# Local transformer on eight cores: a two-tile floor, and one more chunk of W1 in split form

## The chip, the cores and the metric

The kernel runs on one Trainium2 chip, on all 8 of its cores. The metric is the device time in microseconds (us) of the slowest core, for one launch of the program.

## The reference

For each of four batches of 128 rows and 512 columns, x first goes through a cross-attention with a context of 2048 rows and through a causal attention. Their result goes through six layers of a local transformer, each an attention and a gated feed-forward part (FFN). What matters here is a layer's arithmetic:

```python
q = l2norm(q) * qs                       # per head of 64 columns; k alike
q = q * cos * scale + rotate_half(q) * sin * scale
...
hg = xn @ W1 + b1                        # xn: the normed rows, 512 columns
a, gate = jnp.split(hg, 2, -1)           # 1365 columns each
return a * jax.nn.gelu(gate, approximate=False) @ W2 + b2
```

l2norm divides by the larger of the norm and 1e-12. The kernel raises the sum of squares, floored at 1e-24, to the power -0.5.

## The kernel before

**Cores.** Each batch goes to two cores. They repeat its work up to the last product and work out half of its columns each.

**Chunks.** The weights of the local transformer are loaded in chunks of one megabyte (512 rows by 512 columns; fewer for the third gate and value), 17 to a layer: 0 to 5 are k0, q0, k1, q1, v0, v1 (`("qkv", ...)` in `CHUNKS`, line 932), 6 and 7 are Wo, 8 to 13 are gate 0, value 0, gate 1, value 1, gate 2, value 2 of W1, and 14 to 16 are W2. Chunk 9 is thus value 0, the first value's chunk. Chunk c of layer l has the number g = 17 l + c. There are 12 slots (`SLOTS`), used in turn. SyncE issues each load (`load`, line 1166) once the product of the chunk 12 before it is done. So the load of chunk 9 waits for the product of chunk 14 of the layer before, the first part of W2.

**Two kinds of product.** `products` (L1596) takes a chunk as fp32: four matmuls of 128x512, each of which the profile shows as two records. `split_products` (L1612 to L1623) works with a rounded high part and the rest: per 128 rows a matmul of the high parts (L1622), one of the chunk's low part (L1623) and one of the rows' low part (L1612), twelve in all. Which chunks are split is said by `W1_SPLIT` and `is_split` (lines 995 to 1001): in layer 0 only 10 to 13; later 0 to 5 and 10 to 13. The high part of half a chunk is a cast on ScalarE (`high`, L1284), the low part a subtraction on VectorE that overwrites the chunk in its slot (`low`, L1483). The high parts have seven places of their own, used in turn (`high_slot`).

**The order of the work.** It is written out by hand in tables, one for each engine and part of a layer: `ATTENTION_PE`, `FFN_PE`, `ATTENTION_ACT`, `FFN_ACT`, `ATTENTION_DVE`, `FFN_DVE` and `ATTENTION_POOL` (lines 907 to 931). An entry such as `("high", 1, 0, 1)` is the cast of the second half of chunk 0 of the next layer. Each engine works its table strictly in order.

**The start of an attention.** TensorE turns the rows x (L1643, L1645), ScalarE casts them to their high part (L1234), VectorE subtracts for the low part (L1396). Then come the products k0, q0, k1 and q1. For each of these four, r = 0 to 3:

- ScalarE copies the rows out (`rows`, L1243) and squares them (L1245).
- GpSimd multiplies the copy by the sine table (`sines`, L1356).
- VectorE multiplies it by the cosine table (`straight`, L1409), sums the squares of each head (`sums`, L1425), floors the sums (`floor`, L1431) and adds the sines to the cosines (`rotate`, L1440 and L1441, which wait for `sines`).
- GpSimd raises the floored sums to the power -0.5 (`power`, L1364).

VectorE multiplies the keys by that (`scale`, L1420). In the middle of the product q1 TensorE turns the first queries and keys (`("turn", 0)`, L1691). It waits there for the rotation of q0 and the scaled keys. The scores follow (L1705), their maxima on VectorE (`max`, L1446), the exponentials on ScalarE (L1262), their division (L1465) and the turn of the probabilities (L1714).

**The FFN.** TensorE keeps busy with twelve products of constants (`keep_clock`, L1585) while the rows are normed, turns them (L1766), and then works in the order of `FFN_PE`. Each W1 product begins with a row of biases (L1634). `normed_high_part` (L1326) and `normed_low_part` (L1535) make the two parts of the normed rows.

## Time and profile before

| | |
|---|---|
| Time, median of 2 runs | 635.53 us (635.35 to 635.72) |
| Time of the profiled execution | 636.04 us |
| Span of its slowest core, core 7 | 634.3 us |
| Spans of the eight cores | 614.1, 616.7, 632.0, 632.9, 633.1, 633.2, 632.4, 634.3 us |
| Mean granted clock of cores 0 and 1, and of 2 to 7 | 0.951, and 0.903 to 0.904 |
| PE (TensorE matmul) busy | 609.7 us (96%) |
| DVE (VectorE) busy | 402.5 us (63%) |
| ACT (ScalarE) busy | 307.2 us (48%) |
| POOL (GpSimd) busy | 105.6 us (17%) |
| Mean DMA rate | 176 GB/s |

The span goes from the first to the last instruction on a core; the time is that of the whole execution. Times inside the trace are counted from the start of the span. PEclk is the granted TensorE clock as a share of 2.4 GHz. Matmuls are pipelined and their ends are modelled, so the price of a product is read from the distance between starts. All rows of the section below are of core 7.

### The profile page before, as it was taken

The numbers are of one execution on the slowest core, as the hardware profiler recorded it, in microseconds if no ns is written. First come the engines' busy times: TensorE is split into PE (matmuls) and PEld (weight loads), VectorE is DVE, ScalarE is ACT, GpSimd is POOL, SyncE is SP. The second block draws the span as 40 slices with busy tenths as digits, with TensorE's granted clock in tenths as the row PEclk, the third lists the DMA queues.
The fourth block names the chain that finished last, engine by engine and source line by source line (L and its number), as shares of the span: only waits on it lengthen the run. The fifth ranks groups of instructions, "written<-read, shape, count | busy, mean of one in ns | idle before, by whom it ended". The sixth has DMA issues, their size and how long they took to land.

```text
span 634.3 us, 9900 instructions; the slowest of 8 cores (614.1 to 634.3 us)
## 1 busy us (share of the span) xinstructions
PE 609.7 (96%) x3833; PEld 451.8 (71%) x3833; DVE 402.5 (63%) x604; ACT 307.2 (48%) x591; POOL 105.6 (17%) x104
## 2 busy tenths in 40 slices
PE   7999989999998999999999999999999999999997
PEld 4777668888674465787767887597758876687757
DVE  3477776556333756557665587686867687768751
ACT  4333225554121275534756357563766466745721
POOL 2310000000002800007200081005400270008010
PEclk9888888888899888888888899999999999999999
DMA  7341006221713894699448984589838994698000
GB/s 199 106 111 66 1 10 187 74 68 55 213 67 88 262 314 161 200 309 261 163 132 229 316 273 150 168 283 302 279 132 256 328 291 169 219 299 261 20 0 9
DMA packets 65849, 111.50 MB, mean 176 GB/s; under 512 B 6202, under 2 KB 18094, under 8 KB 65804
## 3 DMA queue, kind: packets, MB, share of 16 engines
q1 hardware_dynamic: 65804, 110.88, 56.6%
q8 instruction: 31, 0.51, 0.3%
q14 instruction: 14, 0.11, 0.1%
HBM read 110.74 MB, written 0.13 MB: 175 GB/s over the span
## 4 chain that ended last, share of the span: by engine, by line
PE 55%; ACT 5%; issue 4%; SPq 2%; DMA 2%; DVE 1%; POOL 0%; DVEq 0%; POOLq 0%; ACTq 0%
PE proj L1596 16%; PE proj L1622 8%; PE proj L1612 7%; PE proj L1623 7%; PE score L1596 4%; ACT prob L1262 3%; PE proj L1585 2%; PE score L1705 2%; DMA chunk<-in_L_ffn_W_dram 2%; PE turnb L1691 1%; PE turnb L1727 1%; PE turnb L1714 1%; PE proj L1634 1%; PE turnb L1805 1%; SPq L1202 1%
## 5 line engine op out<-in xcount | busy, mean ns | idle before, releaser
L1483 DVE TENSOR_TENSOR ring_raw_as<-ring_raw,ring_hi 128x1024 fp32r<-128x1024 f32 (+1 forms) x64 | 69.1, 1130 | 1.4 <-ACT ring_hi L1284 1.4
L1356 POOL TENSOR_TENSOR turned_half<-straight,cur_tab 128x512 f32<-128x512 f32 x24 | 34.9, 1454 | 188.1 <-ACT straight L1243 188.0
L1284 ACT CAST ring_hi<-ring_raw 128x1024 fp32r<-128x1024 f32 (+1 forms) x64 | 59.0, 979 | 0.0
L1622 PE MATMUL proj<-ring_hi,x_hi 128*128 128x512 f32 x120 | 50.7, 422 | 0.2
L1483 DVE TENSOR_TENSOR chunk_low<-chunk,ring_hi 128x1024 fp32r<-128x1024 f32 (+1 forms) x44 | 48.8, 1153 | 1.2 <-ACT ring_hi L1284 1.2
L1596 PE MATMUL proj<-ring_raw,xt 128*128 128x512 f32 x96 | 48.3, 652 | 1.2 <-DVE xt L1386 1.1
L1612 PE MATMUL proj<-ring_hi,x_lo 128*128 128x512 f32 x120 | 47.1, 406 | 0.0
L527 DVE TENSOR_REDUCE partmax<-score_a 128x4 f32<-128x2048 f32 x16 | 36.7, 2292 | 12.8 <-PE score_a L738 12.8
L1364 POOL TENSOR_TENSOR rnorm<-ss,minus_half 128x8 f32<-128x8 f32 x24 | 44.4, 1848 | 2.6
L438 ACT ACTIVATE prob_a<-score_a 128x1024 f32<-128x1024 f32 x32 | 32.8, 1025 | 24.5 <-PE score_a L780 23.8
L1284 ACT CAST ring_hi<-chunk 128x1024 fp32r<-128x1024 f32 (+1 forms) x44 | 41.7, 999 | 5.0 <-DMA chunk<-in_L_ffn_W_dram 5.0
L1262 ACT ACTIVATE prob<-score,negmax,rnorm 128x128 f32<-128x128 f32 x96 | 42.4, 463 | 3.4 <-DVE negmax L1454 3.4
L563 DVE TENSOR_TENSOR ring_hi_as<-ring_hi_as,prob_a 128x1024 f32<-128x1024 f32 x24 | 29.4, 1224 | 13.9 <-ACT prob_a L438 13.0
L1243 ACT COPY straight<-proj 128x512 f32<-128x512 f32 x24 | 14.1, 586 | 46.5 <-PE proj L1612 31.7
L1596 PEld LDWEIGHTS proj<-ring_raw,xt 128*128 128x128 f32 x96 | 19.1, 206 | 23.4 <-issue 22.4
L1529 DVE TENSOR_TENSOR prob<-proj,straight 128x512 f32<-128x512 f32 (+1 forms) x18 | 11.4, 633 | 37.6 <-issue 21.8
L1622 PE MATMUL proj<-ring_hi,normed_hi 128*128 128x512 f32 (+1 forms) x96 | 35.2, 367 | 0.0
L1612 PE MATMUL proj<-ring_hi,normed_lo 128*128 128x512 f32 (+1 forms) x96 | 35.1, 366 | 0.0
L638 PE MATMUL unit_a<-ring_hi 128*128 128x512 f32 x64 | 29.5, 461 | 1.8 <-DVE ring_raw_as L506 1.1
L1622 PEld LDWEIGHTS proj<-ring_hi,x_hi 128*128 128x128 f32 x120 | 23.5, 196 | 8.9 <-issue 2.2
L1409 DVE TENSOR_TENSOR qkv_rows<-straight,cur_tab 128x512 f32<-128x512 f32 x24 | 16.5, 689 | 19.7 <-ACT straight L1243 15.1
L1310 ACT ACTIVATE straight<-proj 128x512 f32<-128x512 f32 (+1 forms) x18 | 9.9, 551 | 38.3 <-PE proj L1612 33.5
(240 smaller groups left out, 1401.6 us busy)
## 6 DMA issues: line engine op xcount, KB each, us to landing
ring_raw<-in_L_ffn_Wqkv_dram SPq DMA_DIRECT2D x24, 1024.0 KB, 6.4
ring_raw<-in_L_ffn_W_dram SPq DMA_DIRECT2D x18, 1024.0 KB, 9.6
chunk<-in_L_ffn_W_dram SPq DMA_DIRECT2D x16, 1024.0 KB, 9.8
chunk<-in_L_ffn_Wqkv_dram SPq DMA_DIRECT2D x12, 1024.0 KB, 5.8
ring_raw<-in_L_ffn_Wo_dram SPq DMA_DIRECT2D x6, 1024.0 KB, 8.2
chunk<-in_L_ffn_Wo_dram SPq DMA_DIRECT2D x6, 1024.0 KB, 8.5
ring_raw<-in_L_ffn_W_dram SPq DMA_DIRECT2D x8, 684.0 KB, 9.8
chunk<-in_L_ffn_W_dram SPq DMA_DIRECT2D x4, 684.0 KB, 4.9
```

The costliest lines, as they stand in the source:

```text
L438: nc.scalar.activation(probT[:, n % 4], score[:, at:at + 2], ACT.Exp).then_inc(p_ready, 1)
L527: nc.vector.tensor_reduce(partmax[:, g, :, c], score[:], AX.X, ALU.max).then_inc(partmax_ready, 1)
L638: nc.tensor.matmul(dst, lh, rh, start=first, stop=False)
L1262: ins = nc.scalar.activation(prob[:, a, n], score[:, n], ACT.Exp, bias=negmax[:, a, n:n + 1], scale=rnorm[:, 2 * a + 1, h:h + 1], accum_ou ...
L1284: nc.scalar.copy(high_slot(g)[at], raw[g % SLOTS][at]).then_inc(chunk_high.sem, 1)
L1356: nc.gpsimd.tensor_tensor(turned_half[:, r % 2].rearrange("p (h d) -> p h d", h=HALF), straight[:, r % 2].rearrange("p (h d) -> p h d", h= ...
L1364: nc.gpsimd.tensor_tensor(rnorm[:, r], ss[:, r], minus_half[:], ALU.pow).then_inc(rnorm_ready.sem, 1)
L1483: nc.vector.tensor_tensor(low_part[g % SLOTS][at], raw[g % SLOTS][at], high_slot(g)[at].bitcast(F32), ALU.subtract).then_inc(chunk_low.sem, 1)
L1596: ins = nc.tensor.matmul(dst, lhs(t)[r], raw[g % SLOTS][r, t, cols], start=first and t == 0, stop=last and t == count - 1)
L1612: ins = nc.tensor.matmul(dst, lo_lhs[:, k], hi[:, k, 0:n], start=False, stop=k == 3)
L1622: nc.tensor.matmul(dst, hi_lhs[:, t], hi[:, t, 0:n], start=first and t == 0, stop=False)
L1623: nc.tensor.matmul(dst, hi_lhs[:, t], lo[:, t, 0:n], start=False, stop=False)
```

## The change

The floor's instruction (`floor`) becomes a maximum of the sums and a tile `least` that holds 1e-24 everywhere. GpSimd fills that tile at the start; in layer 0 the first floor waits for it.

Chunk 9 is added to `W1_SPLIT`, except in layer 0, where its number is 9 itself. So in layers 1 to 5 its product has the split form. For this its two casts are put into ScalarE's table of the attention, the first ahead of `("rows", 0)` and the second ahead of `("rows", 1)`. Its two subtractions are put into VectorE's table, the first ahead of `("straight", 0)` and the second between `("floor", 1)` and `("rotate", 1)`. `high` and `low` do nothing for a chunk that isn't split. The number of split chunks in a layer goes from 10 to 11, so the places of the high parts are taken in another sequence.

```diff
--- before.py
+++ after.py
@@ -910,14 +910,14 @@
 FFN_PE = (("gate", 0), ("value", 0), ("gate", 1), ("turn", 0), ("value", 1), ("gate", 2), ("turn", 1), ("value", 2),
     ("out", 0), ("turn", 2), ("out", 1), ("out", 2))
 ATTENTION_TURNS = ("q0", "k0", "q1", "k1", "p0a", "p0b", "m0a", "m0b", "p1a", "p1b", "m1a", "m1b")
-ATTENTION_ACT = (("rows", 0), ("rows", 1), ("rows", 2), ("queries", 0), ("keys", 0), ("rows", 3), ("high", 0, 10, 0),
+ATTENTION_ACT = (("high", 0, 9, 0), ("rows", 0), ("high", 0, 9, 1), ("rows", 1), ("rows", 2), ("queries", 0), ("keys", 0), ("rows", 3), ("high", 0, 10, 0),
     ("high", 0, 10, 1), ("exp", 0, 0), ("exp", 0, 1), ("keys", 1), ("values", 0), ("probs", 0), ("mix", 0, 0),
     ("exp", 1, 0), ("exp", 1, 1), ("values", 1), ("probs", 1), ("high", 0, 11, 0), ("mix", 1, 0), ("high", 0, 11, 1), ("high", 0, 12, 0),
     ("high", 0, 12, 1), ("high", 0, 13, 0), ("high", 0, 13, 1))
 FFN_ACT = (("x_high",), ("high", 1, 0, 0), ("gelu", 0), ("high", 1, 0, 1), ("high", 1, 1, 0), ("high", 1, 1, 1), ("high", 1, 2, 0),
     ("gelu", 1), ("high", 1, 2, 1), ("hidden", 0), ("high", 1, 3, 0), ("high", 1, 3, 1), ("gelu", 2), ("hidden", 1),
     ("high", 1, 4, 0), ("high", 1, 4, 1), ("hidden", 2), ("high", 1, 5, 0), ("high", 1, 5, 1))
-ATTENTION_DVE = (("straight", 0), ("sums", 0), ("floor", 0), ("rotate", 0), ("straight", 1), ("sums", 1), ("floor", 1), ("rotate", 1), ("scale", 0),
+ATTENTION_DVE = (("low", 0, 9, 0), ("straight", 0), ("sums", 0), ("floor", 0), ("rotate", 0), ("straight", 1), ("sums", 1), ("floor", 1), ("low", 0, 9, 1), ("rotate", 1), ("scale", 0),
     ("straight", 2), ("sums", 2), ("floor", 2), ("rotate", 2), ("straight", 3), ("sums", 3), ("floor", 3), ("max", 0, 0), ("negate", 0, 0),
     ("max", 0, 1), ("negate", 0, 1), ("rotate", 3), ("scale", 1), ("invert", 0, 0), ("divide", 0, 0), ("queries", 1),
     ("invert", 0, 1), ("divide", 0, 1), ("probs", 0), ("max", 1, 0), ("negate", 1, 0), ("max", 1, 1), ("negate", 1, 1),
@@ -992,12 +992,12 @@
     raw, low_part = [by_piece(slot[0]) for slot in slots], [by_piece(slot[1]) for slot in slots]
     high_part = [by_piece(slot[0]) for slot in ring]
     HIGHS = len(high_part)
-    W1_SPLIT = (10, 11, 12, 13)
+    W1_SPLIT = (9, 10, 11, 12, 13)
 
 
     def is_split(g):
 
-        return g % NCH in W1_SPLIT or g >= NCH and g % NCH < C_WO
+        return g % NCH in W1_SPLIT and g != W1_SPLIT[0] or g >= NCH and g % NCH < C_WO
 
     def split_no(g):
 
@@ -1036,7 +1036,7 @@
     stats = sb("stats", [P, 12])
     meanvar = sb("meanvar", [P, 2])
     rstd, steady = sb("rstd", [P, 1]), sb("steady", [P, 1])
-    minus_half = sb("minus_half", [P, HALF])
+    minus_half, least = sb("minus_half", [P, HALF]), sb("least", [P, HALF])
     base_tab = sb("base_tab", [P, 4, DH])
     scales = sb("scales", [P, 2, DH])
     cur_tab = sb("cur_tab", [P, 4, DH])
@@ -1274,7 +1274,7 @@
             def high(ahead, c, half):
 
                 g = (l + ahead) * NCH + c
-                if g >= DEPTH * NCH:
+                if g >= DEPTH * NCH or not is_split(g):
                     return
                 act.wait_ge(slot_loaded[g % SLOTS], landed(g))
                 if split_no(g) >= HIGHS:
@@ -1335,7 +1335,8 @@
         nc.gpsimd.memset(by_row, 0.0).then_inc(consts_ready.sem, 1)
         nc.gpsimd.memset(bias_raw, 0.0).then_inc(consts_ready.sem, 1)
         nc.gpsimd.memset(minus_half[:], -0.5).then_inc(consts_ready.sem, 1)
-        pool.wait_ge(consts_ready.sem, 3)
+        nc.gpsimd.memset(least[:], 1e-24).then_inc(consts_ready.sem, 1)
+        pool.wait_ge(consts_ready.sem, 4)
         pool.wait_ge(tables_loaded.sem, 16)
 
         def tables(l):
@@ -1428,7 +1429,9 @@
             def floor(r):
 
                 dve.wait_ge(sums_ready.sem, sums_ready.at(l, r + 1))
-                nc.vector.tensor_scalar(ss[:, r], ss[:, r], 1e-24, None, ALU.max).then_inc(floored.sem, 1)
+                if (l, r) == (0, 0):
+                    dve.wait_ge(consts_ready.sem, 4)
+                nc.vector.tensor_tensor(ss[:, r], ss[:, r], least[:], ALU.max).then_inc(floored.sem, 1)
 
             def rotation(r):
 
@@ -1476,7 +1479,7 @@
             def low(ahead, c, half):
 
                 g = (l + ahead) * NCH + c
-                if g >= DEPTH * NCH:
+                if g >= DEPTH * NCH or not is_split(g):
                     return
                 dve.wait_ge(chunk_high.sem, 2 * split_no(g) + half + 1)
                 at = (slice(None), slice(2 * half, 2 * half + 2), slice(0, width(g)))
```

On ScalarE, at the start of layer 2's attention (`x_hi` is the high part of the turned rows, `straight` the copy of a product's rows, `prob` the place of their squares, `ring_hi` a high part), there stands before:

```order
L1234 CAST x_hi<-turnb 128x256 x2
L1243 COPY straight<-proj 128x512
L1245 ACTIVATE prob<-proj 128x512
L1243 COPY straight<-proj 128x512
L1245 ACTIVATE prob<-proj 128x512
L1243 COPY straight<-proj 128x512
L1245 ACTIVATE prob<-proj 128x512
L1224 COPY qT<-turnb 128x512
L1224 COPY keysT<-turnb 128x512
L1243 COPY straight<-proj 128x512
```

and now:

```order
L1234 CAST x_hi<-turnb 128x256 x2
L1284 CAST ring_hi<-chunk 128x1024
L1243 COPY straight<-proj 128x512
L1245 ACTIVATE prob<-proj 128x512
L1284 CAST ring_hi<-chunk 128x1024
L1243 COPY straight<-proj 128x512
L1245 ACTIVATE prob<-proj 128x512
L1243 COPY straight<-proj 128x512
L1245 ACTIVATE prob<-proj 128x512
L1224 COPY qT<-turnb 128x512
```

A cast of half a chunk stands ahead of the first copy of rows, another ahead of the second.

On VectorE, in layer 2's attention (`ss` are the sums of squares, `qkv_rows` the rotated rows, `turned_half` GpSimd's sines, `chunk_low` the low part), there stands before:

```order
L1396 TENSOR_TENSOR x_lo<-turnb,x_hi 128x256 x2
L1409 TENSOR_TENSOR qkv_rows<-straight,cur_tab 128x512
L1425 TENSOR_REDUCE ss<-prob 128x8
L1431 TENSOR_SCALAR ss<-ss 128x8
L1440 TENSOR_TENSOR qkv_rows<-qkv_rows,turned_half 128x8x32
L1441 TENSOR_TENSOR qkv_rows<-qkv_rows,turned_half 128x8x32
L1409 TENSOR_TENSOR qkv_rows<-straight,cur_tab 128x512
L1425 TENSOR_REDUCE ss<-prob 128x8
L1431 TENSOR_SCALAR ss<-ss 128x8
L1440 TENSOR_TENSOR qkv_rows<-qkv_rows,turned_half 128x8x32
L1441 TENSOR_TENSOR qkv_rows<-qkv_rows,turned_half 128x8x32
```

and now (the line numbers are those of the changed file):

```order
L1397 TENSOR_TENSOR x_lo<-turnb,x_hi 128x256 x2
L1486 TENSOR_TENSOR chunk_low<-chunk,ring_hi 128x1024
L1410 TENSOR_TENSOR qkv_rows<-straight,cur_tab 128x512
L1426 TENSOR_REDUCE ss<-prob 128x8
L1434 TENSOR_TENSOR ss<-ss,least 128x8
L1443 TENSOR_TENSOR qkv_rows<-qkv_rows,turned_half 128x8x32
L1444 TENSOR_TENSOR qkv_rows<-qkv_rows,turned_half 128x8x32
L1410 TENSOR_TENSOR qkv_rows<-straight,cur_tab 128x512
L1426 TENSOR_REDUCE ss<-prob 128x8
L1434 TENSOR_TENSOR ss<-ss,least 128x8
L1486 TENSOR_TENSOR chunk_low<-chunk,ring_hi 128x1024
L1443 TENSOR_TENSOR qkv_rows<-qkv_rows,turned_half 128x8x32
```

The subtractions of chunk 9 stand ahead of the first multiplication and between the second floor and its rotation, and the floors have two tensors as input.

On TensorE, in layer 1's FFN, the product of value 0 (`xt` are the normed rows in fp32, `normed_hi` and `normed_lo` their parts) and the bias row of gate 1 behind it are before:

```order
L1634 MATMUL proj<-bias_rows,chosen_rows 128x512
L1596 MATMUL proj<-ring_raw,xt 128x512 x4
L1634 MATMUL proj<-bias_rows,chosen_rows 128x512
L1622 MATMUL proj<-ring_hi,normed_hi 128x512
L1623 MATMUL proj<-ring_raw_as,normed_hi 128x512
```

and now:

```order
L1637 MATMUL proj<-bias_rows,chosen_rows 128x512
L1625 MATMUL proj<-ring_hi,normed_hi 128x512
L1626 MATMUL proj<-ring_raw_as,normed_hi 128x512
L1615 MATMUL proj<-ring_hi,normed_lo 128x512
L1625 MATMUL proj<-ring_hi,normed_hi 128x512
L1626 MATMUL proj<-ring_raw_as,normed_hi 128x512
L1615 MATMUL proj<-ring_hi,normed_lo 128x512
L1625 MATMUL proj<-ring_hi,normed_hi 128x512
```

The four fp32 matmuls (`x4`) are gone, and groups of three come in their place, four of them, of which the piece shows the first two and the start of the third.

## Rows read from the trace of the kernel before

**Rows 1.** Busy us (and instructions) of PE, PEld, DVE, ACT, POOL; PEclk, DMA share, GB/s
```profile
206.00:368.00 162.00, 158.53 (x689) 114.58 (x688) 101.01 (x164) 84.06 (x169) 31.44 (x27) 0.81 0.76 236
370.00:630.00 260.00, 254.20 (x1352) 191.52 (x1351) 184.92 (x303) 151.35 (x314) 58.34 (x48) 1.00 0.65 203
633.40:634.20 0.80, 0.00 (x0) 0.00 (x0) 0.00 (x0) 0.00 (x0) 0.00 (x0) 0.50 0.02 6
```

**Rows 2.** Bias rows ahead of the W1 products, layer 1, timeline of PE
```profile
331.92 0.92 PE L1634 MATMUL proj<-bias_rows,chosen_rows 100*128 100x512 f32 x1
...
336.38 0.92 PE L1634 MATMUL proj<-bias_rows,chosen_rows 100*128 100x512 f32 x1
...
340.72 0.53 PE L1634 MATMUL proj<-bias_rows,chosen_rows 100*128 100x512 f32 x1
...
344.23 0.35 PE L1634 MATMUL proj<-bias_rows,chosen_rows 100*128 100x342 f32 x1
```

**Rows 3.** The same bias rows in layer 3, timeline of PE
```profile
474.03 0.80 PE L1634 MATMUL proj<-bias_rows,chosen_rows 100*128 100x512 f32 x1
...
477.69 0.80 PE L1634 MATMUL proj<-bias_rows,chosen_rows 100*128 100x512 f32 x1
...
481.43 0.48 PE L1634 MATMUL proj<-bias_rows,chosen_rows 100*128 100x512 f32 x1
...
484.49 0.32 PE L1634 MATMUL proj<-bias_rows,chosen_rows 100*128 100x342 f32 x1
```

**Rows 4.** The first and second sines of layer 3's attention, timeline of POOL
```profile
435.39 1.80 POOL L1356 TENSOR_TENSOR turned_half<-straight,cur_tab 128x512 f32<-128x512 f32 x1 [34.90 <-ACT straight L1243]
...
439.19 1.29 POOL L1356 TENSOR_TENSOR turned_half<-straight,cur_tab 128x512 f32<-128x512 f32 x1
```

**Rows 5.** Layer 3's attention, timeline of DVE; last, the subtractions' group: busy, mean ns
```profile
435.34 0.69 DVE L1409 TENSOR_TENSOR qkv_rows<-straight,cur_tab 128x512 f32<-128x512 f32 x1 [1.98 <-ACT straight L1243]
...
439.41 1.11 DVE L1431 TENSOR_SCALAR ss<-ss 128x8 f32<-128x8 f32 x1
...
L1483 DVE TENSOR_TENSOR ring_raw_as<-ring_raw,ring_hi 128x1024 fp32r<-128x1024 f32 x42 | 49.5, 1218 | 1.4 <-ACT ring_hi L1284 1.4
```

**Rows 6.** Turns of queries and keys (L1691) and probabilities (L1714), layer 3, PE
```profile
441.41 1.25 PE L1691 MATMUL turnb<-ident,qkv_rows 128*128 128x128 f32 x8
...
449.75 1.03 PE L1691 MATMUL turnb<-ident,qkv_rows 128*128 128x128 f32 x8
...
452.00 1.24 PE L1714 MATMUL turnb<-ident,prob 128*128 128x128 f32 x8
```

**Rows 7.** Loads of W1 on the queue, issues of 353 to 360 us
```profile
L1182 SPq DMA_DIRECT2D chunk<-in_L_ffn_W_dram x2: 368/368/368, 353.7 to 358.3; - x2
...
DMA to landing us min/median/max: 6.6/6.6/6.6
```

**Rows 8.** Copies of k0's rows in layers 2, 3, 5, ACT; last, the casts' group
```profile
365.96 0.59 ACT L1243 COPY straight<-proj 128x512 f32<-128x512 f32 x1 [2.03 <-PE proj L1612]
...
434.72 0.59 ACT L1243 COPY straight<-proj 128x512 f32<-128x512 f32 x1 [1.82 <-PE proj L1612]
...
571.55 0.59 ACT L1243 COPY straight<-proj 128x512 f32<-128x512 f32 x1 [1.82 <-PE proj L1612]
...
L1284 ACT CAST ring_hi<-ring_raw 128x1024 fp32r<-128x1024 f32 x44 | 44.4, 1051 | 0.0
```

**Rows 9.** Loads of W1 on the queue, 424 to 436.5 us, then 561 to 564
```profile
L1182 SPq DMA_DIRECT2D ring_raw<-in_L_ffn_W_dram x4: 367/368/368, 424.2 to 434.6; - x4
...
DMA to landing us min/median/max: 10.9/12.0/13.2
...
L1182 SPq DMA_DIRECT2D chunk<-in_L_ffn_W_dram x1: 368/368/368, 561.1 to 561.1; - x1
...
DMA to landing us min/median/max: 10.1/10.1/10.1
```

**Rows 10.** The last products, timeline of PE: start us, us, engine, line
```profile
627.89 3.19 PE L1596 MATMUL proj<-ring_raw,hid 128*128 128x256 f32 x14
```

## The prediction

> **What bounds the kernel now.** I read the stretches of time first, for the clock and the busy engines. From 206 to 368 us TensorE is busy 158.5 of 162 us at a granted clock of 0.81, and from 370 to 630 it is busy 254.2 of 260 us at 1.00 [rows 1]. So almost every microsecond of the five layers with split weights is TensorE's, and the time changes in two ways only: its instruction stream gets shorter or longer, or it is kept waiting somewhere. Then I read its timeline around the first two products of W1 (what the change shortens), and after that the first eight microseconds of an attention on GpSimd, VectorE, ScalarE and the load queue, because that is where the two new casts and the two new subtractions go. I call layers 0 to 5; the change concerns 1 to 5.
>
> **The product of chunk 9 (three products instead of an fp32 one).** Each W1 product begins with a bias row, so the distance from one bias row to the next is the price of a product. At a clock of 0.81 the fp32 product of chunk 9 takes 336.38 - 331.92 = 4.46 us and a split product that follows a split one takes 344.23 - 340.72 = 3.51 [rows 2]. At full clock they take 477.69 - 474.03 = 3.66 and 484.49 - 481.43 = 3.06 [rows 3]. The change to split form costs a little extra once, behind the last fp32 product, and that extra only moves from chunk 10 to chunk 9. So the FFN gets shorter by 0.95 us in layer 1 and by 0.60 in each of layers 2 to 5: 0.95 + 4 x 0.60 = 3.35 us off TensorE. The normed rows' low part is wanted one product sooner; VectorE makes it while the first gate product runs, and I cost that at nothing (without that cover it would be up to 0.6 a layer).
>
> **The floor.** TENSOR_SCALAR on 8 elements took 1.11 us: it started at 439.41 and ended at 440.52, just after GpSimd's sines, which ran from 439.19 to 440.48 [rows 4, 5]. It is held until GpSimd's operation is over. As a maximum of two tiles it has a two-tensor form. A two-tensor operation with 512 elements took its 0.69 us although GpSimd's sines began 0.05 us behind it [rows 4, 5], so for 8 elements I take about 0.2, bounded by 0 and by 0.69. What this gives is little: the rotation behind the floor waits for the same sines, and GpSimd's power for the floor cannot begin before the sines are over either. Power starts 0.1 us sooner, and in the last of the four floors of a layer the row maxima start sooner, so that the exponentials do. Their next meeting with TensorE is the turn of the first probabilities, eight transposes in 1.24 us where eight that wait for nothing took 1.03 [rows 6]. That is 0.2 us a layer, 5 x 0.2 = 1.0 us off (bounds: 0, and 0.9 a layer, which is what the held floor costs at most).
>
> **The subtraction behind the second floor.** It is 1.22 us of VectorE [rows 5], it has two inputs in SBUF, and it falls on the second sines. The first sines of an attention start with such an operation beside them and take 1.80 us; the second run beside a reduction and the floor and take 1.29 [rows 4]. So 0.69 us of a two-input operation cost GpSimd 0.5, and 1.22 us should cost it its streaming part, about 1.0 (bounds: 0 if the slowdown has another cause, and 1.3, a whole operation). The rotation of the second rows waits for these sines, and the turn of queries and keys on TensorE waits for the rotation: it starts at 441.41, 0.9 us behind the sines' end, with no time to spare, and its eight transposes take 1.25 instead of 1.03 [rows 6]. So at full clock this microsecond goes on the path, less the 0.1 of the floor. At 0.81 the first six products leave TensorE later while GpSimd is no slower, so I take nothing for layer 1 (bound 1.0) and 0.9 for layer 2, in which the clock rises.
>
> **The cast that is now first on ScalarE.** It waits for chunk 9 to land, and behind it are queued the copies of k0's rows, the second cast, q0's rows and so on; VectorE's subtraction stands in front of the same rows there. Layer 2: of the chunks issued at 353.7 and 358.3 the later one (chunk 10) landed 6.6 us after its issue, at 364.9, so chunk 9, one megabyte ahead of it, was in about 3 us sooner, while k0's product was done at 365.96 [rows 7, 8]. With a cast of 1.05 us [rows 8] nothing is late. Layer 3, the first whole one at full clock: chunk 9 issued at 424.2, and with the middle landing of 12.0 us [rows 9] it is there at 436.2. The cast ends at 437.3, while k0's product was done at 434.72 [rows 8]. That is 2.6 us late. Layer 5: 561.1 + 10.1 + 1.05 = 572.25 against 571.55 [rows 8, 9], 0.7 late; layer 4 I take with the same 0.7. The 0.60 that the FFN ahead won makes TensorE arrive sooner but not the chunk, since the queue is then working off a backlog. So the waits are 2.6 + 0.6 = 3.2, 1.3 and 1.3 us: 5.8 in all. In these three layers the first subtraction also covers about 0.55 us of the first sines, by the ratio above. With the second subtraction, less the 0.1, that is 0.55 + 1.07 - 0.1 = 1.5 us for each, 4.5 in all.
>
> **The sum.** -3.35 (products) - 1.0 (exponentials sooner) + 0.9 (layer 2) + 4.5 (GpSimd held up, layers 3 to 5) + 5.8 (chunk 9 not there) = +6.85 us. The profiled execution has a span of 634.3 us and a time of 636.04; its span would be 641.2. The median of the runs shown, 635.53, lies 0.5 us below the profiled one, so I forecast 635.5 + 6.9 = 642.4 us, slower by 1.1%. A measurement of this kernel can tell about 2% from no change, 12.7 us here, and the forecast is inside.
>
> **A rule of the Trainium skill against the change.** The floor's rows show VectorE held by GpSimd, and the first sines' rows show GpSimd slowed by VectorE [rows 4, 5]. "SBUF — State Buffer", section "Who interferes with whom", says that a VectorE instruction with two SBUF inputs contends with a GpSimd one that reads SBUF, and its section "SBUF: two separate sides" that whoever starts first keeps the shared port pair for the whole instruction. By the rule the new floor, with both inputs in SBUF, is held just as the old one. The traces agree for the side that starts second at 435.39; none of them shows a two-input VectorE operation that starts while sines run. By the price taken above the sum is 642.4 us, by the rule it is rival 4's.
>
> **The rivals.**
> 1. The chunk is in time: it lands 8 to 9 us after its issue in every layer, or the backlog starts later because TensorE stands. Then the 5.8 and the 0.55 of each layer go, and the 0.9 and about 3 x 1.0 stay: -3.35 - 1.0 + 0.9 + 2.9 = -0.5, 635 us. For it speaks layer 2, against it the landings of 12.0 and 10.1.
> 2. The change does what it says: in time, and the subtraction doesn't slow the sines. -3.35 - 1.0 = -4.4, 631.2 us. Against it speak the 1.80 and 1.29.
> 3. The clock falls in the new waits. At the end the last products end at 631.1 and at 633.4 the granted clock is 0.50, the lower level of 1.2 GHz [rows 1, 10]. So an idle time of some 2.3 us can be enough. The new waits at the turn are 3.2 + 1.5 = 4.7 us in layer 3 and 2.8 in layers 4 and 5. Where that happens, a few us of products run at half speed; I price one at 2 us, three at 6: if the low clock lasts about as long as the idle time before it, half of 2.3 to 4.7 us is lost, and no row here tells how long it does last. It decides once a wait passes the 2.3; 644 to 648.5 us. With chunk 9 landing 13.2 us after its issue, the largest of the landings [rows 9], in layers 4 and 5 as well, it goes to 642.4 + 2 x 3 + 2 = 650.5, slower by over 2%. Against it: one core's idle end is all there is to judge by.
> 4. A GpSimd operation that has started holds VectorE's two-input ones. Then the floor wins nothing (+1.0), the second subtraction follows the sines instead of lying beside them (about as dear), and in layers 3 to 5 the sines slip in between the first subtraction and the multiplication of k0, which comes 1 us later: 642.4 + 1.0 + 3.0 = 646.4 us.
>
> Rival 4 is what the rule of the Trainium skill above would make of the change.
>
> **Chances.** The forecast 0.47 (alone 639 to 646), rival 1 0.18, rival 2 0.08, rival 3 0.17, rival 4 0.10. The range is 633.5 to 649.5: from just below rival 1 to the upper part of rival 3. Faster by over 2% 0.02, within 2% 0.88, slower by over 2% 0.10.
>
> **What would show it.** Right: in layers 3 to 5 ScalarE's first cast of the attention waits for the DMA of the chunk and k0's copy starts over 1 us behind its product; the second sines take some 2.3 us; TensorE waits over 2 us at the turn of queries and keys; the FFN is shorter by 0.6 from its first bias row to its third; the floors take 0.2. Wrong: no wait of that cast, sines of 1.3 us beside the subtraction, floors that still end with the sines, or a granted clock under 1.00 after 370 us.

## The result and the profile after

The changed kernel took 651.57 us (median of 13 executions, 646.27 to 669.85) where the kernel before took 635.56 (median of 10) on the same chip. The ratio is 1.0231 with a 95% interval of 1.0181 to 1.0280: slower by 1.8 to 2.8%, so slower for certain, but whether by over 2% is not settled. The forecast was 642.4 us and its range ended at 649.5. The profiled execution took 649.9 us against 636.04 before, 13.9 us more, and its slowest core, core 4, has a span of 648.1 us. Some executions of every kernel here, the one before included, had cores whose granted clock was lower than in the others; the ratios are of the executions without this, and beside them I compare cores of one execution and the time from one layer to the next. Up to 368 us the two profiled cores had nearly the same granted clock, 0.83 before and 0.84 now, so the 13.8 us between their spans do not come from there.

The page of the changed kernel, the chain that ended last:

```profile
PE 49%; DMA 7%; ACT 6%; DVE 4%; SPq 2%; issue 2%; DVEq 0%; ACTq 0%
```

The kernel before had TensorE busy for 96% of its span, and its chain was 55% PE, 5% ACT and 2% DMA. Now TensorE is busy for 94%, and loads have gone from 2 to 7% of the chain. The view of the waits says where TensorE stood, and for whom ScalarE did (core 4, 100 to 640 us: waited for, total, times, longest):

```profile
PE turnb L1694 <- DVE qkv_rows L1444: 12.1, 4, 5.0
...
ACT ring_hi L1284 <- DMA ring_raw<-in_L_ffn_W_dram: 6.8, 2, 3.8
ACT ring_hi L1284 <- DMA chunk<-in_L_ffn_W_dram: 5.8, 2, 4.8
```

The first line did not exist before: the turn of queries and keys started with nothing before it [rows 6]. Of the last line, 4.8 us are the first layer's cast of chunk 10, a wait that the kernel before had as well (experiment 11); the casts of chunk 9 waited 3.8, 3.0 and 1.0 us, in layers 3, 4 and 5. The turn's four waits, layer by layer, are 0.5 us in layer 2, 5.0 in layer 3, 4.3 in layer 4 and 2.3 in layer 5. This is how the one of layer 3 comes about. ScalarE's timeline, core 4 (start us, us, line, operation, and in brackets the idle time before it and who ended that):

```profile
436.10 1.05 ACT L1284 CAST ring_hi<-ring_raw 128x1024 fp32r<-128x1024 f32 x1 [3.79 <-DMA ring_raw<-in_L_ffn_W_dram]
437.05 0.58 ACT L1243 COPY straight<-proj 128x512 f32<-128x512 f32 x1
```

VectorE's, the same stretch:

```profile
437.18 1.23 DVE L1486 TENSOR_TENSOR ring_raw_as<-ring_raw,ring_hi 128x1024 fp32r<-128x1024 f32 x1 [4.42 <-ACT ring_hi L1284]
438.32 1.79 DVE L1410 TENSOR_TENSOR qkv_rows<-straight,cur_tab 128x512 f32<-128x512 f32 x1
...
440.74 0.17 DVE L1434 TENSOR_TENSOR ss<-ss,least 128x8 f32<-128x8 f32 x1
...
441.51 0.68 DVE L1410 TENSOR_TENSOR qkv_rows<-straight,cur_tab 128x512 f32<-128x512 f32 x1
...
442.82 1.18 DVE L1434 TENSOR_TENSOR ss<-ss,least 128x8 f32<-128x8 f32 x1
443.92 1.21 DVE L1486 TENSOR_TENSOR ring_raw_as<-ring_raw,ring_hi 128x1024 fp32r<-128x1024 f32 x1
445.06 0.42 DVE L1443 TENSOR_TENSOR qkv_rows<-qkv_rows,turned_half 128x256 f32<-128x256 f32 x1
```

GpSimd's:

```profile
437.71 1.85 POOL L1357 TENSOR_TENSOR turned_half<-straight,cur_tab 128x512 f32<-128x512 f32 x1 [36.81 <-ACT straight L1243]
440.99 1.77 POOL L1365 TENSOR_TENSOR rnorm<-ss,minus_half 128x8 f32<-128x8 f32 x1 [1.43 <-DVE ss L1434]
442.72 1.26 POOL L1357 TENSOR_TENSOR turned_half<-straight,cur_tab 128x512 f32<-128x512 f32 x1
444.08 2.55 POOL L1365 TENSOR_TENSOR rnorm<-ss,minus_half 128x8 f32<-128x8 f32 x1
```

And TensorE's:

```profile
437.72 0.39 PE L1615 MATMUL proj<-ring_hi,x_lo 128*128 128x512 f32 x1
437.94 0.39 PE L1625 MATMUL proj<-ring_hi,x_hi 128*128 128x512 f32 x1
...
445.87 1.74 PE L1694 MATMUL turnb<-ident,qkv_rows 128*128 128x128 f32 x8 [5.04 <-DVE qkv_rows L1444]
...
447.83 0.63 PE L1626 MATMUL proj<-ring_raw_as,x_hi 128*128 128x512 f32 x1
448.26 0.63 PE L1615 MATMUL proj<-ring_hi,x_lo 128*128 128x512 f32 x1
...
455.65 1.04 PE L1694 MATMUL turnb<-ident,qkv_rows 128*128 128x128 f32 x8
```

Read them together. The cast of chunk 9 waits 3.79 us for its load, until 436.10, and k0's copy behind it starts at 437.05, where before it started at 434.72 [rows 8]. The first subtraction stands in VectorE until 438.3, the sines start at 437.71, and the multiplication that follows takes 1.79 us instead of 0.69 [rows 5]: it ends only after the sines do (439.56). The second floor, in its new two-tile form, takes 1.18 us, as long as the old one's 1.11 beside the sines [rows 5], and ends with them. The second subtraction comes after it and takes 1.21 us. So the rotation begins at 445.06 and the turn at 445.87, 4.5 us later than before [rows 6]. Behind it the products start 0.43 us apart, where ahead of the wait they are 0.22 apart (437.72 and 437.94): that is the clock. From the first turn to the second it takes 9.78 us, against 8.34 before [rows 6]. The windows show the granted clock (start:end, length, busy PE, PEld, DVE, ACT, POOL, then PEclk, DMA share, GB/s):

```profile
446.20:449.50 3.30, 3.30 (x12) 2.74 (x11) 2.70 (x6) 1.18 (x2) 3.20 (x3) 0.50 0.28 108
450.00:517.00 67.00, 63.51 (x343) 49.36 (x341) 48.08 (x74) 42.35 (x83) 10.80 (x11) 1.00 0.72 229
518.00:524.60 6.60, 5.43 (x18) 3.69 (x18) 4.38 (x10) 1.96 (x4) 5.49 (x4) 0.50 0.46 176
...
593.00:596.20 3.20, 3.20 (x11) 1.67 (x11) 2.04 (x5) 1.48 (x4) 3.10 (x3) 0.50 0.03 8
```

0.50 is the lower level, 1.2 GHz. Before, the mean between 370 and 630 us was 1.00 [rows 1]; now a stretch at 0.50 comes with each of the three long waits. In layers 3 and 5 it sets in 0.3 and 1.4 us after the turn has started, in layer 4 while TensorE still waits.

The products did get shorter. The bias rows of layer 1 and of layer 3, those that stand ahead of chunk 9 and behind chunk 11:

```profile
332.48 0.92 PE L1637 MATMUL proj<-bias_rows,chosen_rows 100*128 100x512 f32 x1
...
343.74 0.35 PE L1637 MATMUL proj<-bias_rows,chosen_rows 100*128 100x342 f32 x1
...
479.74 0.79 PE L1637 MATMUL proj<-bias_rows,chosen_rows 100*128 100x512 f32 x1
...
489.52 0.32 PE L1637 MATMUL proj<-bias_rows,chosen_rows 100*128 100x342 f32 x1
```

In layer 1 these are 11.26 us against 12.31 [rows 2], in layer 3 9.78 against 10.46 [rows 3]: 1.05 and 0.68 us less.

**The sum closes within half a microsecond.** Waits at the turn 12.1 us; from the first turn to the second +1.44, +2.38 and +1.56 us in layers 3, 4 and 5, together 5.4 for the clock; products -1.05 - 4 x 0.68 = -3.8. That is +13.7, and the spans differ by 648.1 - 634.3 = 13.8. The sum leaves out that the first turn of layer 1 already stood 0.4 us later (295.74 against 295.31).

### The profile page after: what moved, and what is told of

Same layout as the page of the kernel before. It is cut to its first block, busy times and chain, and to the rows that moved or that the text cites. A ratio compares the mean times of both kernels' runs of the same rounds, so it can differ in the third digit from the quotient of the medians.

```text
span 648.1 us, 9977 instructions; the slowest of 8 cores (624.7 to 648.1 us)
## 1 busy us (share of the span) xinstructions
PE 612.3 (94%) x3853; PEld 459.3 (71%) x3853; DVE 414.0 (64%) x614; ACT 317.3 (49%) x601; POOL 110.9 (17%) x105
## 4 chain that ended last, share of the span: by engine, by line
PE 49%; DMA 7%; ACT 6%; DVE 4%; SPq 2%; issue 2%; DVEq 0%; ACTq 0%
PE proj L1599 12%; PE proj L1625 7%; PE proj L1626 7%; PE proj L1615 7%; ACT prob L1262 4%; DMA ring_raw<-in_L_ffn_W_dram 4%; DMA chunk<-in_L_ffn_W_dram 3%; PE score L1599 3%; PE proj L1588 3%; PE score L1708 2%; PE turnb L1694 2%; PE turnb L1730 2%; PE turnb L1717 1%; PE proj L1637 1%; DVE qkv_rows L1410 1%
## 5 line engine op out<-in xcount | busy, mean ns | idle before, releaser
L1486 DVE TENSOR_TENSOR ring_raw_as<-ring_raw,ring_hi 128x1024 fp32r<-128x1024 f32 (+1 forms) x70 | 76.4, 1137 | 10.0 <-ACT ring_hi L1284 10.0
L1284 ACT CAST ring_hi<-ring_raw 128x1024 fp32r<-128x1024 f32 (+1 forms) x70 | 65.4, 986 | 7.0 <-DMA ring_raw<-in_L_ffn_W_dram 6.8
L1486 DVE TENSOR_TENSOR chunk_low<-chunk,ring_hi 128x1024 fp32r<-128x1024 f32 (+1 forms) x48 | 53.7, 1159 | 3.4 <-ACT ring_hi L1284 3.4
L1284 ACT CAST ring_hi<-chunk 128x1024 fp32r<-128x1024 f32 (+1 forms) x48 | 45.9, 1004 | 5.8 <-DMA chunk<-in_L_ffn_W_dram 5.8
L1365 POOL TENSOR_TENSOR rnorm<-ss,minus_half 128x8 f32<-128x8 f32 x24 | 47.1, 1964 | 6.4 <-DVE ss L1434 4.3
L1625 PE MATMUL proj<-ring_hi,normed_hi 128*128 128x512 f32 (+1 forms) x116 | 43.2, 373 | 0.0
L1615 PE MATMUL proj<-ring_hi,normed_lo 128*128 128x512 f32 (+1 forms) x116 | 43.1, 372 | 0.0
L563 DVE TENSOR_TENSOR ring_hi_as<-ring_hi_as,prob_a 128x1024 f32<-128x1024 f32 x24 | 29.4, 1224 | 13.9 <-ACT prob_a L438 13.0
L1599 PE MATMUL proj<-ring_raw,xt 128*128 128x512 f32 x72 | 36.5, 657 | 1.2 <-DVE xt L1387 1.1
L1626 PE MATMUL proj<-ring_raw_as,x_hi 128*128 128x512 f32 x72 | 29.2, 406 | 0.0
L1410 DVE TENSOR_TENSOR qkv_rows<-straight,cur_tab 128x512 f32<-128x512 f32 x24 | 19.8, 824 | 13.6 <-ACT straight L1243 9.8
L640 PE MATMUL unit_a<-ring_hi,ring_raw_as 128*128 128x512 f32 x64 | 27.4, 427 | 0.0
```

Of the source, the lines that this page charges most:

```text
L1284: nc.scalar.copy(high_slot(g)[at], raw[g % SLOTS][at]).then_inc(chunk_high.sem, 1)
L1365: nc.gpsimd.tensor_tensor(rnorm[:, r], ss[:, r], minus_half[:], ALU.pow).then_inc(rnorm_ready.sem, 1)
L1486: nc.vector.tensor_tensor(low_part[g % SLOTS][at], raw[g % SLOTS][at], high_slot(g)[at].bitcast(F32), ALU.subtract).then_inc(chunk_low.sem, 1)
L1599: ins = nc.tensor.matmul(dst, lhs(t)[r], raw[g % SLOTS][r, t, cols], start=first and t == 0, stop=last and t == count - 1)
L1615: ins = nc.tensor.matmul(dst, lo_lhs[:, k], hi[:, k, 0:n], start=False, stop=k == 3)
L1625: nc.tensor.matmul(dst, hi_lhs[:, t], hi[:, t, 0:n], start=first and t == 0, stop=False)
```

## The experiments

All kernels differ from the changed one as their edit says, unless another is named; `...` marks what is left out of an edit. Twelve were run, in three groups; the kernels of a group ran on one chip together with the kernel before. On these chips the clock was near 1.00 throughout, so the kernel before took 603 to 605 us, and the late chunk could hurt in all five layers instead of three.

**1. The floor alone** (`e1_floor_only`): chunk 9 is not split. The tables and `is_split` are those of the kernel before.

```diff
-    W1_SPLIT = (9, 10, 11, 12, 13)
+    W1_SPLIT = (10, 11, 12, 13)
...
```

> The floor's two-tile form alone, chunk 9 as before. Theory (the cost comes from the two casts and subtractions at the head of the attention): within 1 us of the kernel before, since the rotation and the power behind the floor wait for GpSimd's sines anyhow; a floor that starts while sines run still takes 0.6 to 1.1 us, as it does in the changed kernel (1.18 us at 442.82), so it gives nothing. Rival (the new floor is itself to blame, or it is a real gain): over 2 us slower, or at least 1 us faster with floors of 0.2 us.

Measured: 603.04 us, ratio 0.9992 (0.9983 to 1.0002). The interval includes no change and ends at a gain of 1.0 us: the two-tile floor is worth nothing that these runs can tell. The group of its 24 floors in core 0, minimum, median and maximum in ns:

```profile
L1434 DVE TENSOR_TENSOR ss<-ss,least x24: 518/603/1091, 185.4 to 542.3; 128x8 f32<-128x8 f32 x24
```

and the same group in core 7 of the kernel before, first chip:

```profile
L1431 DVE TENSOR_SCALAR ss<-ss x24: 521/606/1185, 205.8 to 582.9; 128x8 f32<-128x8 f32 x24
```

The medians agree within 3 ns. The one floor of 0.17 us (440.74 in the changed kernel) was one that came when the sines were over.

**2. The split alone** (`e2_split_only`): the old floor.

```diff
-                nc.vector.tensor_tensor(ss[:, r], ss[:, r], least[:], ALU.max).then_inc(floored.sem, 1)
+                nc.vector.tensor_scalar(ss[:, r], ss[:, r], 1e-24, None, ALU.max).then_inc(floored.sem, 1)
```

> The split of chunk 9 with its casts and subtractions as in the changed kernel, with the floor in its old form. Theory: all of the loss is here, 646 to 654 us, within 2 us of the changed kernel; TensorE waits 10 to 13 us in four waits at the turn of queries and keys on the slowest core. Rival (the floor and the split work against each other): at least 5 us below the changed kernel.

Measured: 624.5 us, ratio 1.0348 (1.0325 to 1.0372). The microseconds expected were those of the first chip; the loss is all here, as the theory said. One execution of it holds a comparison that no edit could make as well: core 0 got chunk 9 in time and core 6 did not. The same program, the same 240 to 620 us; core 0:

```profile
PE turnb L1694 <- DVE qkv_rows L1444: 4.7, 5, 0.9
```

core 6:

```profile
PE turnb L1694 <- DVE qkv_rows L1444: 21.6, 5, 5.9
...
ACT ring_hi L1284 <- DMA ring_raw<-in_L_ffn_W_dram: 10.5, 3, 4.6
ACT ring_hi L1284 <- DMA chunk<-in_L_ffn_W_dram: 4.8, 2, 3.2
```

Their spans are 593.3 and 623.9 us. Of these 30.6 us, 8.3 had arisen by the first copy of layer 1 (a wait for chunk 10 in layer 0 has a part in them, see experiment 11), the other 22 in layers 1 to 5. The first copies of layers 3 and 4 give the time of a layer; core 0:

```profile
393.14 0.59 ACT L1243 COPY straight<-proj 128x512 f32<-128x512 f32 x1 [0.87 <-PE proj L1615]
...
461.78 0.59 ACT L1243 COPY straight<-proj 128x512 f32<-128x512 f32 x1 [0.87 <-PE proj L1615]
```

core 6:

```profile
412.07 0.58 ACT L1243 COPY straight<-proj 128x512 f32<-128x512 f32 x1
...
486.75 0.58 ACT L1243 COPY straight<-proj 128x512 f32<-128x512 f32 x1
```

and core 0 of the kernel with the floor alone:

```profile
393.95 0.59 ACT L1243 COPY straight<-proj 128x512 f32<-128x512 f32 x1 [1.82 <-PE proj L1615]
...
462.42 0.59 ACT L1243 COPY straight<-proj 128x512 f32<-128x512 f32 x1 [1.82 <-PE proj L1615]
```

So a layer takes 68.47 us without the split, 68.64 with the split and the chunk in time, and 74.68 with the chunk late. Even on the lucky core the split wins nothing: it saves about 0.7 us of products and loses 0.94 us at the turn, since the subtraction behind the second floor stands in front of the rotation.

**3. Both subtractions behind the scaling of the first keys** (`e3_lows_behind_turn`).

```diff
-ATTENTION_DVE = (("low", 0, 9, 0), ("straight", 0), ...
+ATTENTION_DVE = (("straight", 0), ...
-    ("floor", 1), ("low", 0, 9, 1), ("rotate", 1), ("scale", 0), ...
+    ("floor", 1), ("rotate", 1), ("scale", 0), ("low", 0, 9, 0), ("low", 0, 9, 1), ...
```

> As the changed kernel, but both subtractions of chunk 9 stand behind the scaling of the keys; the casts stay at the head of ScalarE's table. Theory: only the wait for the chunk is left at the turn, 3.2 us in layer 3 and about 1.5 to 2 in layers 4 and 5, instead of 5.0 and about 3.5; the wait of some 3.8 us of ScalarE's cast for the DMA stays in layer 3. Then the clock falls in fewer places: 638 to 645 us. Rival (the late chunk does all of it and the subtractions' place is worth nothing): 648 to 654 us.

Measured: 625.52 us, ratio 1.0359 (1.0339 to 1.0380), no better than with them ahead. TensorE's waits, core 7, 240 to 620 us:

```profile
PE turnb L1694 <- DVE qkv_rows L1444: 16.7, 10, 3.2
```

Ten waits instead of five: the first turn waits less, and the second one now waits too, 2.3 us in layers 1 and 5 and 0.6 to 0.9 in the others. The two subtractions take 3.4 us together in their new place (564.91 in layer 5), because GpSimd's third sines slip in between them, and they stand in front of the second turn's rows. Every layer still has one wait of over 2.2 us, and a stretch at the lower clock in each, as in experiment 2. So the rival has the time right, and its reason, that the subtractions' place is worth nothing, is wrong: a wait was traded for another.

**4. The wait filled in layers 3 to 5** (`e4_fill_wait`): products of constants whose result nobody reads stand ahead of the first turn's wait, so that TensorE isn't idle.

```diff
+                        if a == 0 and l >= 3:
+                            keep_clock(dst, 16 if l == 3 else 12)
...
```

> As the changed kernel, but TensorE works 16 products of constants (layer 3) or 12 (layers 4 and 5), 3.7 and 2.7 us at full clock, ahead of its wait at the turn. Theory (the idle wait lets the clock fall to 0.50, and that costs some 5 us on top of the waits): no stretch of 0.50 between 370 and 630 us, 643 to 647 us, and about the same waits in sum. Rival (the clock is no cost, the waits are all): 650 to 655 us.

Measured: 625.17 us, ratio 1.0315 (1.0292 to 1.0338). The waits in layers 3 and 4 were filled up to 1.1 and 1.3 us and the clock stayed; core 6, two windows around the first turns:

```profile
420.00:440.00 20.00, 18.84 (x106) 13.46 (x105) 18.45 (x33) 12.81 (x32) 15.83 (x12) 1.00 0.75 250
490.00:512.00 22.00, 20.65 (x115) 14.97 (x113) 19.18 (x34) 14.35 (x33) 15.81 (x12) 1.00 0.81 253
```

The first turn of layer 3 and the second:

```profile
428.25 1.32 PE L1696 MATMUL turnb<-ident,qkv_rows 128*128 128x128 f32 x8 [1.13 <-DVE qkv_rows L1444]
...
436.65 1.03 PE L1696 MATMUL turnb<-ident,qkv_rows 128*128 128x128 f32 x8
```

and the same two in the split-only kernel, core 6:

```profile
420.88 1.97 PE L1694 MATMUL turnb<-ident,qkv_rows 128*128 128x128 f32 x8 [4.29 <-DVE qkv_rows L1444]
...
430.50 1.03 PE L1694 MATMUL turnb<-ident,qkv_rows 128*128 128x128 f32 x8
```

8.40 us with the clock held, 9.62 with the clock gone after the wait: the fall costs 1.2 us in this layer. In the filled kernel itself, layers 3, 4 and 5 have 8.4 us between the turns, and layers 1 and 2, whose waits of 6.1 and 4.8 us were not filled and where 0.50 was granted, 10.9 and 11.0. So the longer way between the turns is the clock's. It is a second price on a wait, not the main one: the whole kernel came to 1.0315, about 2 us under experiment 2, with intervals that overlap.

**5. The changed kernel again, in the second group** (`c0_changed`).

> The changed kernel itself, beside the others of this call. The last call's chip granted the full clock nearly throughout (603.9 us before). If this one does too, all five layers are in the state that layers 3 to 5 had: 5 waits of 4 to 6 us at the turn, 620 to 626 us, ratio 1.03 to 1.04. Where two stretches of 0.81 stand before 370 us it is 1.02 to 1.025, as first measured. Rival (the loss doesn't depend on the clock): a ratio of 1.023 on any chip.

Measured: a median of 643.2 us in 6 executions, the two lowest 628.50 and 628.71, where the kernel before had 604.23 and 605.71 as its lowest: about 4%, as expected where the full clock is granted, and not the rival's 2.3. Here too cores of one execution part by their waits: 18 to 24 us at the turn in the five cores with spans of 621.5 to 626.9 us, 7.0 to 9.2 in the three with 598.8 to 604.2.

**6. Chunk 9 not loaded** (`e5_no_load`). In layers 1 to 5 the chunk is left unloaded: casts, subtractions and products work on what lies in its slot. The first cast waits for the last product that used the slot, where it waited for the load.

```diff
+            if l and c == 9:
+                return
...
-                act.wait_ge(slot_loaded[g % SLOTS], landed(g))
+                if c == 9:
+                    act.wait_ge(chunk_done.sem, g - SLOTS + 1)
+                else:
+                    act.wait_ge(slot_loaded[g % SLOTS], landed(g))
```

> As the changed kernel, but chunk 9 isn't loaded in layers 1 to 5: its casts, subtractions and product work on what lies in the slot, so the first cast never waits for a transfer. Theory (chunk 9's landing and the subtractions' place share the loss): no wait of the casts for the DMA, waits at the turn of 1 to 2.5 us instead of 4 to 6, ratio 1.00 to 1.012. Rival (the late chunk is all of it): waits at the turn under 0.5 us and a ratio of 0.990 to 0.996, the whole gain of the split product. Rival (the landing is no matter): ratio 1.03 or more.

Measured: 606.05 us (604.15 to 621.05), as the kernel before, whose two lowest in this group were 604.23 and 605.71. Core 4, 240 to 620 us:

```profile
PE turnb L1701 <- DVE qkv_rows L1451: 4.7, 5, 0.9
```

All casts and subtractions are still in the order of the changed kernel, and the five waits are the 0.94 us of the core that got its chunk in time. No cast of chunk 9 waits for a load and k0's copy comes with its product. What remains without the late landing is a draw; what the changed kernel loses above it comes with the landing. An estimate from this: of the 12.1 us of waits on the first chip 0.5 (layer 2) and about 3 x 0.94 are the second subtraction's, and some 8.8, with the falls of the clock, the late chunk's. (A megabyte less per layer also relieves the queue, which this kernel can't tell from the missing wait; the two cores of the split-only run can.)

**7. The wait filled in all five layers** (`e9_fill_all`): 12 products of constants, 2.76 us, ahead of each first turn. The edit is that of experiment 4, with this difference to it:

```diff
-                        if a == 0 and l >= 3:
-                            keep_clock(dst, 16 if l == 3 else 12)
+                        if a == 0 and l >= 1:
+                            keep_clock(dst, 12)
```

> As the changed kernel, with 12 products of constants (2.75 us at full clock) ahead of TensorE's wait at the first turn in each of layers 1 to 5. In the last call, with such products in layers 3 to 5, the first turn stood 8.4 us ahead of the second, and without them, behind a fall of the clock, 9.6 to 9.8. Theory (the fall costs 1.2 to 1.4 us a layer): no 0.50 between 230 and 600 us and 4 to 7 us below the changed kernel. Rival (the products start a new wait or heat the chip): no gain over the changed kernel, within 2 us.

Measured: 624.49 us (622.51 to 642.70), 6 us under it at the lowest where the changed kernel had 628.50. The theory's gain came, its clock only in part. The waits of core 6 sank to 7.7 us in four, and 0.50 was granted behind two of them, those of 1.95 us in layer 1 and 2.05 in layer 3 (9.9 and 10.0 us from turn to turn), and not behind those of 1.58 and 2.12. So less of the clock was lost, but what fills a wait doesn't shorten it.

**8. Each cast one place later** (`e6_one_place_later`): behind the first and the second copy, both subtractions behind the scaling.

```diff
-ATTENTION_ACT = (("high", 0, 9, 0), ("rows", 0), ("high", 0, 9, 1), ("rows", 1), ("rows", 2), ...
+ATTENTION_ACT = (("rows", 0), ("high", 0, 9, 0), ("rows", 1), ("high", 0, 9, 1), ("rows", 2), ...
...
```

> One cast of chunk 9 stands behind the first copy and one behind the second, and both subtractions stand behind the scaling of the first keys. Late-chunk theory (the chunk lands 10 to 13 us after its issue and ScalarE's head sits there): the first copy is no longer held, but the second waits for the landing, so the first query turn should wait 0 to 1 us and the second turn, the scaling or the second pair's products 2 to 4 us instead; from layer to layer 71 to 73.5 us in cores with a late chunk against 73 to 76 in the changed kernel, some 614 to 620 us in all where the kernel before takes 603. Rival (the order in which ScalarE's copies and casts stand does not matter, only the 1.2 us of each subtraction ahead of VectorE's rotation): the same as with both subtractions behind the scaling alone, 73.4 to 73.9 us a layer and 625 us. A second rival (one place is enough): 67.8 us a layer and 594 to 600 us.

Measured: the lowest 620.74 and 621.33 us, ratio 1.0265 (1.0224 to 1.0306): a little over the range of the late-chunk theory and under the rival's 625. Core 0, 240 to 620 us:

```profile
PE turnb L1694 <- DVE qkv_rows L1444: 11.8, 7, 2.3
```

ScalarE waits 4 us for chunk 9 in place of 15 (experiment 2), and a layer takes 72.06 us (first copies at 409.48 and 481.54), inside the 71 to 73.5 expected. But this is not the late chunk any more. The first turn waits for 0 to 0.3 us in all five layers, also where the cast behind the first copy waited 1.5 us for its load. The second turn waits 2.3 us in all five, and a stretch at 0.50 follows each time. Layer 5, in which no cast of chunk 9 waited for a load, ScalarE, VectorE and TensorE:

```profile
554.46 1.05 ACT L1284 CAST ring_hi<-chunk 128x1024 fp32r<-128x1024 f32 x1
...
560.63 3.44 DVE L1486 TENSOR_TENSOR chunk_low<-chunk,ring_hi 128x1024 fp32r<-128x1024 f32 x2
...
570.92 1.68 PE L1694 MATMUL turnb<-ident,qkv_rows 128*128 128x128 f32 x8 [2.26 <-DVE qkv_rows L1444]
```

The subtractions' place does that, as in experiment 3. So the place on ScalarE counts, one place later took away nearly all of what the late chunk cost on this core, and what is left of the loss, some 4 us a layer against experiment 9, is of VectorE's table. The casts of this experiment with the subtractions of the next were not run.

**9. The changed work in later gaps** (`e7_later_gaps`, and again in the third group as `e7_later_gaps_again`): chunk 9's casts and subtractions take the places of chunk 10's, and those of 10 and 11 move on by a place or two, the last of VectorE's into the FFN.

```diff
-ATTENTION_ACT = (("high", 0, 9, 0), ("rows", 0), ("high", 0, 9, 1), ("rows", 1), ("rows", 2),
-    ("queries", 0), ("keys", 0), ("rows", 3), ("high", 0, 10, 0), ("high", 0, 10, 1), ("exp", 0, 0), ...
+ATTENTION_ACT = (("rows", 0), ("rows", 1), ("rows", 2),
+    ("queries", 0), ("keys", 0), ("rows", 3), ("high", 0, 9, 0), ("high", 0, 9, 1), ("exp", 0, 0), ...
...
```

> As the changed kernel, but the casts and subtractions of chunk 9 take the places that chunk 10's had, and those of 10 and 11 move back by one or two places each, into gaps of ScalarE and VectorE. Theory: chunk 9 has long landed by then, the head of the attention is as before the change, TensorE waits nowhere for over 1 us at the turn of queries and keys, and the shorter product is kept: 0.6 us a layer at full clock, ratio 0.993 to 0.998. Rival (the split product costs elsewhere, in more work for VectorE or a starved FFN): ratio 1.005 or more.

> The changed kernel with chunk 9's casts and subtractions where chunk 10's stood, and those of chunks 10 and 11 a place or two later. Theory: nothing of chunk 9 stands in front of the first turn, so no wait there, no fall of the clock, the first multiplication at 0.69 us, and 67.7 us from layer to layer on every core against 68.45 in the kernel with the floor alone: 5 x 0.73 = 3.7 us from the products; and chunk 10's cast of the first layer no longer waits 3 to 6 us for its load, which costs some cores 5 to 7 us before. In all 593 to 596 us where the kernel before takes 603, ratio 0.983 to 0.988. Rival (the one look was a lucky one, or the later places make the second half of W1 late): 600 to 606 us, ratio 0.995 to 1.005, with waits of the products for their chunks.

Measured: 593.81 us and 593.75 at the lowest, ratio 0.9829 (0.9786 to 0.9871) to the kernel before in the third group. This version is faster than both kernels, by 1.3 to 2.1% than the one before. It too has 11 split chunks a layer, so their number and the sequence of the high parts' places are not what costs. All of TensorE's waits of core 6 between 240 and 620 us:

```profile
PE turnb L1717 <- ACT probT L1224: 4.5, 5, 0.9
```

The turn of queries and keys isn't among them. The line shown, a wait of the probabilities' turn, is in every kernel of these groups. A layer (third group, core 6):

```profile
394.41 0.59 ACT L1243 COPY straight<-proj 128x512 f32<-128x512 f32 x1 [1.82 <-PE proj L1615]
...
462.16 0.59 ACT L1243 COPY straight<-proj 128x512 f32<-128x512 f32 x1 [1.82 <-PE proj L1615]
```

67.75 us, against 68.47 with the floor alone: the products' 0.7 us, now kept.

**10. The same with the old floor** (`e8_later_gaps_old_floor`).

> The same as the run with the later places, with the floor as a maximum with a constant again. Theory (the new floor gains nothing and costs nothing): the same time within 0.5 us, 593 to 596 us, medians of the floor's duration alike. Rival (the two-tile floor frees the exponentials earlier once nothing else stands in the way): 1 to 3 us slower than that run.

Measured: the lowest 594.26 and 595.47 us, beside 593.75 and 595.53 with the new floor. No difference; the floor is worth nothing here either.

**11. The later gaps without the split** (`e10_gaps_no_split`): chunk 9 keeps its fp32 product, chunks 10 and 11 keep the later places.

> The later places for chunks 10 and 11, but chunk 9 not split, so its products are the four-pass ones of the kernel before. It tells how much of the gain of the later places is the split and how much the later cast of chunk 10. Theory: 68.4 us from layer to layer, no wait of the first layer's chunk 10, so 596.5 to 598.5 us: 5 to 7 us under the kernel before in its slowest core, and 3 to 4 over the run with the split. Rival (all of the gain is the split): 602 to 604 us. Second rival (all of it is the place): 593 to 595 us.

Measured: 597.82 us, ratio 0.9877 (0.9851 to 0.9903), and 68.42 us a layer. So of the 1.7% that the later gaps win, 1.2 belong to the place and 0.5 to the split. The two intervals overlap a little, but the layers say the same: 5 x 0.67 = 3.4 us for the split. The place's part is in the first layer: on some cores its cast of chunk 10 had to wait. Core 6 of the kernel with the floor alone, 600.6 us long:

```profile
203.46 1.99 ACT L1284 CAST ring_hi<-chunk 128x1024 fp32r<-128x1024 f32 x2 [6.01 <-DMA chunk<-in_L_ffn_W_dram]
```

The exponentials stand behind it. From the first copy of layer 0 to that of layer 1 this core takes 79.03 us and the same run's core 0 takes 73.59; in the kernel without the split and with the later places it is 72.8. The kernel before had that cost all along, a wait of 5.0 us on ScalarE in its profiled core, and its slowest core set the time.

## Why the prediction was wrong, step by step

The median of 651.57 us lies 9.2 us above the forecast of 642.4. The profiled execution explains 6.9 of them: the forecast made its span 641.2 us and it was 648.1. The rest is that the profiled execution lay 0.5 us above the median before and lies 1.7 us below it now.

**The clock, left out of the sum: the step that failed.** The forecast named waits of 4.7 us in layer 3 and 2.8 in 4 and 5, and in rival 3 that 2.3 us of idle time can be enough for the lower level, but it put nothing of that into its sum and gave the case 0.17. With waits of 5.0, 4.3 and 2.3 us the clock fell three times of three and took 5.4 us. The forecast's own sizes met rival 3's condition in every one of the three layers; the rival was no alternative to the forecast but its consequence. The price per fall was fair: 2 us guessed, 1.4 to 2.4 measured. Its reason was not: the low clock was to last as long as the idle time before it, but behind waits of 5.0, 4.3 and 2.3 us it lasted 3.4, 6.8 and 3.4. In layer 3 it was granted from about 446.1 to 449.6 us, and the turn had begun at 445.87, so nearly all of it fell on work.

**The floor, -1.0: failed, it is 0.** The floor alone gives 0.9992 (0.9983 to 1.0002). The step said that a two-tensor operation starts beside the sines; its row, 435.34 against 435.39, was one in which VectorE had started first [rows 4, 5]. The rows after show the other order, 1.18 us beside sines of 1.26. This is the rule of rival 4. "SBUF — State Buffer", sections "SBUF: two separate sides" and "Who interferes with whom", in the Trainium skill says that the one that starts first keeps the shared pair for its whole instruction; the trace agrees for the sines, with 1.18 and 1.79 us beside them, and does not for GpSimd's power (the last section), where the measurement decides.

**The second subtraction slows the sines: failed in its way, right in its size.** The sines took 1.26 us, not 2.3. The subtraction followed them and stood 1.14 us before the rotation (443.92 to 445.06). In the kernel without a late chunk that costs 0.94 us a turn; the forecast had 0.9 to 1.0.

**The first subtraction covers 0.55 us of the sines: failed.** The sines took 1.85 us, hardly longer than the 1.80 before. But they started during the subtraction and so ahead of the multiplication of k0, and that took 1.79 us instead of 0.69, 1.1 us and not 0.55. Rival 4 said 1 us.

**The chunk isn't there: right in sum, and in layer 3.** The chunk of layer 3 was in at 436.1, forecast 436.2. In layer 4, for which the forecast took the landing of layer 5, it came 11.7 us after its issue (497.71 to 509.40), which made the wait 4.3 instead of 2.8 us; in layer 5 the wait was 2.3. Together the forecast's waits are 0.9 + 4.7 + 2.8 + 2.8 = 11.2 us for layers 2 to 5, and 0.5 + 5.0 + 4.3 + 2.3 = 12.1 were measured. By an estimate from the rows, the held multiplication (1.1) and the second subtraction (1.0) make 2.1 us in each of layers 3 to 5 where the forecast had 1.5, and the chunk is 2.9, 2.2 and 0.2 us late where it had 3.2, 1.3 and 1.3.

**The products, -3.35: right, a little small.** 1.05 + 4 x 0.68 = 3.8 us by the bias rows; 0.72 us a layer by the first copies of experiments 1 and 9.

The difference of 6.9 us between the forecast's +6.85 and the +13.8 measured is thus 5.4 (clock) + 1.0 (floor) + 0.9 (waits) - 0.45 (products). Rivals 3 and 4 had the missing pieces; they were summed each for itself, and both came true at once on top of the forecast's own waits, rival 4's 3.0 us for the multiplication only in part, since the forecast already had 0.55 us in each of these layers. Rival 1 (the chunk in time) is what single cores showed on the other chips, at a draw as it said, but the time is that of the slowest core. Rival 2, the change as meant, occurs only with the later places.

What stays open: why some cores of one execution get their megabytes of W1 in 6 to 9 us and others in 10 to 12.4 (cores 0 and 6 of experiment 2, loads issued around the end of an FFN). Nor was it tried to let GpSimd's sines start behind the multiplication, which would separate the 1.1 us of the held multiplication from the rest of the wait on a core with a late chunk.
